# A two-layer attention kernel on eight cores: filler products removed, x loaded with channels on partitions, row maxima in bf16

## The chip, the cores and the metric

The kernel runs on the 8 cores of one Trainium2 chip, each on its own 4 images of 32, without any exchange between cores. The metric is device time in microseconds (us) of the slowest core. Engines: PE is TensorE (PEld its weight load), DVE VectorE, ACT ScalarE, POOL GpSimd, SP SyncE, which here only issues DMAs.

## The reference

Input x is 32 images of 16x16 pixels with 256 channels; the output has the same shape. Cut to what matters here:

```
y = x + conv_attn(group_norm(x))          # 32 groups of 8 channels; shifted 8x8 windows
t = y + causal_attn(layer_norm(y))        # 16 heads of 16, the 256 tokens of an image
t = t + experts(layer_norm(t))            # 8 experts, the best two of each token

conv_attn: q,k,v = xw @ Wq.T, xw @ Wk.T, xw @ Wv.T + bv      # per window, 64 tokens
           logits = unit(q) . unit(k) * scale + 16 * sigmoid(relative bias)
           softmax over the window, masked across the seam; o @ Wo.T + bo
causal_attn: softmax(q k^T / 4, causal) @ v @ w_out           # per image, 256 tokens
group_norm: (g - mean(g)) / sqrt(var(g) + eps), over the pixels and the 8 channels of a group
```

In the code an image is one sequence of 256 tokens, so the causal attention has two blocks of 128 queries per image. A softmax is computed by subtracting an approximate row maximum, which cancels in the quotient; how exactly the maximum is known doesn't matter to the result.

## The kernel before

A core works on two pairs of images (pair 0 and pair 1, 512 tokens each), and everything for both pairs stays in SBUF. The order of the work is written out by hand: `ORDER` (L84) lists for each engine the phases in the order in which that engine executes them, a phase being a name and a pair ("G1.0" is phase G1 of pair 0). Each engine walks its list and runs its part of the phase; `PER` counts which semaphore a phase raises, and `at()` turns "phase X of pair p is done" into a value to wait for. So an engine that waits in one phase holds all its later phases. PSUM is three buffers p0 to p2 of two banks each, handed out in turn in the order of PE's list (`USES`, `assign()`), and two single banks p6 and p7.

The phases that this change and its prediction touch:

- **Loads.** SP issues x of pair 0 in window order (L368, one DMA of 512 KB, tokens on partitions), two pieces of the first weights (L375, 512 KB each, SBUF tile w_raw), x of pair 1 (L371), eight constants and the other weights. ACT issues the two 64 KB constants ident and avg (L433, L434). identb, the identity in bf16, comes with later constants (L378).
- **G1** turns x to channels on partitions: 8 PE transposes (`to_channels`, L1051) into a buffer; ACT copies the two halves to SBUF (L480, L483, tile gn_c); DVE takes the statistics of 4 pieces out of PSUM (L670, L678).
- **G2a, G2b**: two tiny PE products with avg (L1137) average over the 8 channels of a group; DVE and ACT make 1/sqrt from them (L781 to L794, L450, L452); ACT normalizes gn_c in 4 pieces (L490). In ACT's list **P1**, the rounding of the first weights to w_h (L445), stands ahead of G2b; in DVE's list P1, the rest w_l = w_raw - w_h (L661), stands behind G2b.
- **G3x** splits the normalized x in a high and a low part; **G3a to G3d** are the q, k, v products (`high_low`, L1012, three products for one in high precision).
- **M0 to M3** compute window logits in bf16 on PE, and DVE reduces them to row maxima cm (L947). **Mr** turns cm to rows: 16 PE products of cm (128x16) with ident, f32, into p6 (L1297); ACT writes them negated in bf16 as neg (L575). **Ws0 to Ws3** are the logits proper: four products with the mask (L1312), 16 that add the maxima (L1319, bf16, 16 rows by 128 columns, four row groups of the array side by side), 48 of q with k (L1328); ACT takes exponentials (L612), DVE multiplies the bias in (L982).
- **LM1a to LM2c** and **LM1r, LM2r** are the same for the causal attention: products L1237 and L1247, maxima lm by DVE (L941), 12 turning products (L1260), neg (L571); **S10 to S23** are its logits (L1377, L1383, L1388; ACT L594), **V10** and on its products with v (L1406).
- **WOt** turns the window attention's result; ACT (L636) and DVE (L998) take it out in 18 instructions each. **WOp** is its projection; DVE adds it to x (L972). **L1n, L1t**: layer norm and its turn.

**Filler products.** `FILL` (L126) names seven places at which PE issues products that nobody reads, 38 in all, of identb with causal_q over 512 columns (`keep_warm`, L1030), after the wait for a phase's first buffer and ahead of its work:

```
FILL = {("LM1b", 1): 8, ("LM1c", 1): 4, ("LM2a", 0): 12, ("M0", 1): 4, ("M1", 0): 2, ("S10", 0): 2, ("Ws0", 1): 6}
```

Of the kernel before, what the change touches and what calls it, by code (L numbers as in the profile page):

```python
# [70 lines left out]
def places(tp):  # L71
# [3 lines left out]
    for w, wr, wc, rows, cols, r0, c0 in pieces(tp):  # L75
# [10 lines left out]
        G1.0 G2a.0 G2b.0 G1.1 T1.0 G3a.0 G2a.1 T2.0 G2b.1 G3b.0 G3c.0 G3d.0 G3a.1 G3b.1 T3.0 T4.0 T6.0 G4q.0 G4k.0 G3c.1  # L86
        G3d.1 M0.0 M1.0 M2.0 M3.0 Mr.0 Ws0.0 G4q.1 G4k.1 Ws1.0 M0.1 Wv0.0 M1.1 M2.1 Ws2.0 Wv1.0 Ws3.0 M3.1 Wt0.0 Mr.1
        Wt1.0 Wv2.0 Wv3.0 Wt2.0 Wt3.0 WOt.0 Ws0.1 WOp.0 Ws1.1 Wv0.1 Ws2.1 L1t.0 Wt0.1 Wv1.1 Ws3.1 L2.0 Wt1.1 Wv2.1
        LM1a.0 LM1b.0 Wv3.1 Wt2.1 Wt3.1 LM1c.0 WOt.1 LM2a.0 LM1r.0 S10.0 LM2b.0 V10.0 S11.0 LM2c.0 WOp.1 S12.0 V11.0
        S13.0 V12.0 LM2r.0 V13.0 S20.0 LT1.0 S21.0 V20.0 S22.0 V21.0 L1t.1 S23.0 V22.0 V23.0 L2.1 LT2.0 LM1a.1 LM1b.1  # L90
# [5 lines left out]
        G1.0 P1.0 G2b.0 G1.1 G3a.0 G2b.1 T2.0 G3b.0 G3c.0 G3d.0 T2x.0 G3n.0 G3a.1 G3b.1 G4q.0 G4k.0 G3c.1 G3d.1 G4o.0
        Mr.0 G3n.1 Ws0.0 G4q.1 G4k.1 Ws1.0 G4o.1 Wv0.0 Ws2.0 Ws3.0 Wv1.0 Mr.1 Wv2.0 Wv3.0 P2.0 WOt.0 Ws0.1 Ws1.1 L1n.0
        Wv0.1 Ws2.1 L1t.0 Wv1.1 Ws3.1 L2.0 Wv2.1 Wv3.1 WOt.1 LM1r.0 S10.0 S11.0 S12.0 Q1a.0 S13.0 L1n.1 LM2r.0 Q1b.0
        S20.0 S21.0 S22.0 L1t.1 S23.0 Q2a.0 P3.0 Q2b.0 L2.1 LM1r.1 LOt.0 S10.1 S11.1 LM2r.1 S12.1 E1n.0 S13.1 Q1a.1
# [1398 lines left out]
```

## Time and profile before

| | us |
|---|---|
| runs of the kernel before, device time | 291.78, 304.92, 289.97 |
| their median | 291.78 |
| the profiled execution, device time | 289.4 |
| its span on the slowest core (core 1) | 287.6 |
| spans of the 8 cores | 281.9 to 287.6 |
| PE busy on core 1 | 243.7 (85%) |
| DVE busy | 183.2 (64%) |
| ACT busy | 120.7 (42%) |

The execution at 304.92 was a disturbed one and stands here only because the median is over three. Times in the rows are us from the start of core 1's span. In a timeline row the first number is the start, the second the length of the (merged) instructions, x their count, and in brackets the idle time of that engine just before and what ended it. "PEclk" and "clock" are the granted clock of TensorE as a share of 2.4 GHz: 1.00 is 2.4 GHz and 0.50 is 1.2 GHz. A product in plain f32 is two PE instructions, so 16 of them count as x32; in bf16 it is one.

### The profile page before, as it was taken

To read this page: it belongs to the slowest core of one execution; us is meant where nothing else is said; L and a number is where in the kernel's file an instruction comes from. 1 tells how busy PE (TensorE), PEld (TensorE's weight loads), DVE (VectorE), ACT (ScalarE), POOL (GpSimd) and SP (SyncE) were. 2 spreads that over 40 slices of the span, in tenths; PEclk is the share of its full clock that TensorE was granted. 3 is DMA by queue.
4 is the path that set the end of the run, shared out by engine and by line. 5 is a ranking of instruction groups with operands and counts; after the bars stand their busy time and mean duration, and the time that the engine had idled before them with its cause. 6 is when DMAs were issued, how large, how long until landed. Compare 5 with 4: busy or idle time off the path is not lost.

```text
span 287.6 us, 7433 instructions; the slowest of 8 cores (281.9 to 287.6 us)
## 1 busy us (share of the span) xinstructions
PE 243.7 (85%) x3250; PEld 180.1 (63%) x3250; DVE 183.2 (64%) x408; ACT 120.7 (42%) x232; POOL 4.8 (2%) x14
## 2 busy tenths in 40 slices
PE   0479989889876996978989989878989999799995
PEld 0357876466654764856548668534756778568684
DVE  2385889597451498068847412599841597878975
ACT  1455839277345545560343788403466410110000
POOL 4000000000000000000000002000000000000000
PEclk9999999779978899995999999999999999999999
DMA  6896004000000000000000000000000000000101
GB/s 114 239 249 233 2 0 149 2 2 2 5 2 2 0 6 2 2 0 2 2 0 3 2 2 2 0 0 2 2 3 2 0 2 18 21 18 0 36 22 36
DMA packets 5840, 8.56 MB, mean 30 GB/s; under 512 B 1844, under 2 KB 4784, under 8 KB 5552
## 3 DMA queue, kind: packets, MB, share of 16 engines
q1 hardware_dynamic: 5360, 7.93, 9.8%
q8 instruction: 26, 0.43, 0.6%
q10 hardware_dynamic: 288, 0.13, 0.3%
q0 software_dynamic: 160, 0.02, 0.1%
q14 instruction: 6, 0.05, 0.1%
HBM read 7.03 MB, written 1.05 MB: 28 GB/s over the span
## 4 chain that ended last, share of the span: by engine, by line
PE 57%; DVE 25%; ACT 8%; DMA 4%; issue 4%; SPq 0%; DVEq 0%; ACTq 0%
PE p L1012 23%; DVE lm L941 5%; DMA w_raw<-in_w_all 4%; DVE res L722 4%; PE p L1388 3%; PE p L1051 3%; PE p L1030 3%; PE p L1406 3%; PE p L1377 3%; PE p L1328 2%; ACT split_buf L594 2%; DVE cm L947 2%; ACT ring L612 2%; PE p L1312 2%; PE p L1247 2%
## 5 line engine op out<-in xcount | busy, mean ns | idle before, releaser
L722 DVE SCALAR_TENSOR_TENSOR res<-p,gates,res 128x256 f32<-128x256 f32 x64 | 30.8, 483 | 6.7 <-PE p L1012 4.1
L594 ACT ACTIVATE split_buf<-p 128x768 f32<-128x768 f32 x32 | 24.2, 810 | 22.0 <-PE p L1388 20.5
L941 DVE TENSOR_REDUCE lm<-p 128x4 f32<-128x1024 f32 (+1 forms) x24 | 28.0, 1219 | 6.5 <-PE p L1247 6.3
L1012 PE MATMUL p<-w_h 128*128 128x512 f32 x64 | 25.8, 404 | 1.5 <-DVE res L722 1.5
L1012 PE MATMUL p<-w_h,s_h 128*128 128x256 f32 (+1 forms) x80 | 25.3, 317 | 1.8 <-issue 1.8
L612 ACT ACTIVATE ring<-p 64x512 f32<-64x512 f32 x32 | 19.0, 593 | 18.7 <-PE p L1328 18.3
L1012 PE MATMUL p<-w_h,w_l 128*128 128x512 f32 x64 | 25.0, 391 | 0.0
L1012 PE MATMUL p<-w_l,w_h 128*128 128x512 f32 x64 | 24.9, 390 | 0.0
L1012 PE MATMUL p<-w_l,s_h 128*128 128x256 f32 (+1 forms) x80 | 24.8, 310 | 0.0
L1012 PE MATMUL p<-w_h,s_l 128*128 128x256 f32 (+1 forms) x80 | 24.7, 309 | 0.0
L1012 PEld LDWEIGHTS p<-w_h,s_h 128*128 128x128 f32 x80 | 15.6, 194 | 3.6 <-issue 2.3
L1012 PEld LDWEIGHTS p<-w_l,s_h 128*128 128x128 f32 x80 | 15.6, 195 | 0.9
L1012 PEld LDWEIGHTS p<-w_h,s_l 128*128 128x128 f32 x80 | 15.5, 194 | 0.7
L1237 PE MATMUL p<-causal_q,identb 128*128 128x256 bf16 (+1 forms) x48 | 11.3, 334 | 5.5 <-DVE lm L941 2.9
L1012 PEld LDWEIGHTS p<-w_h 128*128 128x128 f32 x64 | 12.0, 188 | 4.8 <-DVE res L722 2.3
L1406 PE MATMUL p<-split_buf,lv 128*17 128x256 f32 (+1 forms) x256 | 13.1, 328 | 1.3 <-ACT split_buf L594 1.3
L1051 PE MATMUL p<-ident,qkf 128*128 128x128 f32 x64 | 9.7, 301 | 5.3 <-DVE qkf L702 3.5
L982 DVE TENSOR_TENSOR ring<-ring,ebias 128x512 f32<-128x512 f32 x16 | 10.6, 687 | 5.1 <-ACT ring L612 5.1
L1012 PEld LDWEIGHTS p<-w_h,w_l 128*128 128x128 f32 x64 | 12.0, 188 | 2.7
L1012 PEld LDWEIGHTS p<-w_l,w_h 128*128 128x128 f32 x64 | 12.0, 188 | 2.2
L947 DVE TENSOR_REDUCE cm<-p 128x8 f32<-128x512 f32 x16 | 10.0, 685 | 3.8 <-PE p L1285 3.8
L989 DVE RECIPROCAL rw<-p 128x16 f32<-128x16 f32 x8 | 2.0, 255 | 15.8 <-PE p L1358 15.8
(241 smaller groups left out, 507.1 us busy)
## 6 DMA issues: line engine op xcount, KB each, us to landing
w_raw<-in_w_all SPq DMA_DIRECT2D x4, 512.0 KB, 9.5
w_raw<-in_w_all SPq DMA_DIRECT2D x2, 1024.0 KB, 11.9
res<-in_x_nat SPq DMA_DIRECT2D x2, 512.0 KB, 4.1
out<-res SPq DMA_DIRECT2D x8, 128.0 KB, 1.7
oT<-in_x_win SPq DMA_DIRECT2D x1, 512.0 KB, 6.2
ring<-in_x_win SPq DMA_DIRECT2D x1, 512.0 KB, 12.7
pick<-in_c_pick SPq DMA_DIRECT2D x1, 128.0 KB, 4.9
ident<-in_c_ident ACTq DMA_DIRECT2D x1, 64.0 KB, 6.4
```

The costliest lines, as they stand in the source:

```text
L594: act.activation(ring_l[:, 2 * (m % 2) + s], pb[b][:].rearrange("p (h c) -> p h c", h=2)[:, :, 0:384], ACT.Exp).then_inc(free[b], 1)
L612: o = act.activation(ring[own, t % 2, 512 * s:512 * s + 512].rearrange("p (n q) -> p n q", q=NW), pb[b][own, :].rearrange("p (n c) -> p n ...
L722: v.scalar_tensor_tensor(res[i][:, t, :], pb[b][:, D * k:D * k + D], gates[i][:, 4, t, e:e + 1], res[i][:, t, :], ALU.mult, ALU.add).then_ ...
L941: v.tensor_reduce(dst, src, AX.X, ALU.max).then_inc(free[b], 1)
L947: v.tensor_reduce(cm[i][:, t, 8 * s:8 * s + 8].rearrange("p (j h) -> p j h", j=2), pb[b][:].rearrange("p (j c) -> p j c", j=2)[:, :, 0:256 ...
L982: v.tensor_tensor(pr, pr, ebias[:, 8 * s:8 * s + 8], ALU.mult).then_inc(S["c_prob"], 1)
L1012: o = pe.matmul(dst, lhs[a](k), rhs[b](k), start=first and n == 0, stop=n == len(terms) - 1, skip_group_check=not first)
L1030: pe.matmul(pb[b][:, 0:512], identb[:], causal_q[:].unsqueeze(1).to_broadcast([P, 4, P]), start=True, stop=True)
L1051: o = pe.transpose(pb[b][:, 512 * ct + P * t:512 * ct + P * t + P], src[:, t, P * ct:P * ct + P], ident[:])
L1237: pe.matmul(bank[-1].rearrange("p (h k) -> p h k", k=keys)[:, :, keys - P:keys], identb[:], causal_q[:].unsqueeze(1).to_broadcast([P, per, ...
L1377: pe.matmul(diagonals, identb[:], causal_k[:].unsqueeze(1).to_broadcast([P, 2, P]), start=True, stop=False, skip_group_check=True)
L1406: o = pe.matmul(dst, lv[i][:, 2 * blk + k0, head(m // 2, m % 2, j), :], ring_l[:, 2 * (m % 2) + j // 2, j % 2, c0:c1], start=k0 == 0, stop ...
```

## The change

- x is stored in DRAM with channels ahead of tokens (`x_chan`, on the host), and each half of it (128 channels) is loaded straight into gn_c. For pair 0 SP loads the second half and ACT the first, both 256 KB; ACT's DMAs are now avg, x's first half, identb, ident, in this order. Pair 1 is one DMA of SP in its old place. Phase G1 is gone from PE's and ACT's lists; DVE's G1 waits for the DMAs and takes its statistics from SBUF.
- cm and lm are bf16, and their turning products use identb.
- `FILL` is empty: none of the 38 products is issued.
- PE's first wait is for identb instead of ident; the two phases that first need ident wait for it themselves.

```diff
-        G1.0 G2a.0 G2b.0 G1.1 T1.0 G3a.0 G2a.1 T2.0 ...
+        G2a.0 G2b.0 T1.0 G3a.0 G2a.1 T2.0 ...
...
-        G1.0 P1.0 G2b.0 G1.1 G3a.0 G2b.1 T2.0 ...
+        P1.0 G2b.0 G3a.0 G2b.1 T2.0 ...
...
-FILL = {("LM1b", 1): 8, ("LM1c", 1): 4, ("LM2a", 0): 12, ("M0", 1): 4, ("M1", 0): 2, ("S10", 0): 2, ("Ws0", 1): 6}
+FILL = {}
...
-        cm = [sb(f"cm{p}", [P, NT, HEADS]) for p in range(PAIRS)]
-        lm = [sb(f"lm{p}", [P, NT, HEADS]) for p in range(PAIRS)]
+        cm = [sb(f"cm{p}", [P, NT, HEADS], BF16) for p in range(PAIRS)]
+        lm = [sb(f"lm{p}", [P, NT, HEADS], BF16) for p in range(PAIRS)]
...
-            sp.dma_start(xw[0], x_win[0]).then_inc(DMA["xwin_loaded"][0], 16)
+            sp.dma_start(gn_c[0][:, 1], x_chan[0, 1]).then_inc(DMA["xchan_loaded"][0], 16)
...
-                    sp.dma_start(xw[1], x_win[1]).then_inc(DMA["xwin_loaded"][1], 16)
+                    sp.dma_start(gn_c[1], x_chan[1].rearrange("c p t -> p c t")).then_inc(DMA["xchan_loaded"][1], 16)
...
         def _(act):
+            act.dma_start(avg[:], c_avg).then_inc(avg_loaded, 16)
+            act.dma_start(gn_c[0][:, 0], x_chan[0, 0]).then_inc(DMA["xchan_loaded"][0], 16)
+            act.dma_start(identb[:], c_identb).then_inc(identb_loaded, 16)
             act.dma_start(ident[:], c_ident).then_inc(ident_loaded, 16)
-            act.dma_start(avg[:], c_avg).then_inc(avg_loaded, 16)
...
-                if phase == "G1":
-
-                    b, c = BUF["G1", i, 0]
-                    wait(act, full[b], c + 1)
-                    act.activation(gn_c[i][:, 0], pc[b][:, 0], ACT.Copy).then_inc(S["gn_raw"], 1)
-
-                    wait(act, S["v_step"], at("v_step", "G1", i, 2))
-                    act.activation(gn_c[i][:, 1], pc[b][:, 1], ACT.Copy).then_inc(S["gn_raw"], 1)
...
-                    b, c = BUF["G1", i, 0]
-                    wait(v, full[b], c + 1)
-                    stats("G1", i, 0, [pc[b][:, n // 2, 256 * (n % 2):256 * (n % 2) + 256] for n in range(4)], mgs[i])
+                    v.wait_ge(DMA["xchan_loaded"][i], 32 if i == 0 else 16)
+                    stats("G1", i, 0, [gn_c[i][:, n // 2, 256 * (n % 2):256 * (n % 2) + 256] for n in range(4)], mgs[i])
...
-            pe.wait_ge(ident_loaded, 16)
+            pe.wait_ge(identb_loaded, 16)
...
-                    pe.wait_ge(DMA["xwin_loaded"][i], 16)
-                    to_channels("G1", i, xw[i])
...
-                            o = pe.matmul(p6[32 * r:32 * r + HEADS, P * k:P * k + P], lm[i][:, t, :], ident[:],
+                            o = pe.matmul(p6[32 * r:32 * r + HEADS, P * k:P * k + P], lm[i][:, t, :], identb[:],
...
-                            o = pe.matmul(p6[32 * r:32 * r + HEADS, P * t:P * t + P], cm[i][:, t, :], ident[:],
+                            o = pe.matmul(p6[32 * r:32 * r + HEADS, P * t:P * t + P], cm[i][:, t, :], identb[:],
```

## Rows read from the trace of the kernel before

**Rows 1.** The page, part 4: the chain that ended last, by engine and by line.
```profile
PE 57%; DVE 25%; ACT 8%; DMA 4%; issue 4%; SPq 0%; DVEq 0%; ACTq 0%
```
**Rows 2.** Cores: span and mean granted TensorE clock, two of the eight.
```profile
core 0: 287.2 us, clock 0.950
...
core 5: 281.9 us, clock 0.987
```
**Rows 3.** DMA issues: KB each, us from issue to landing.
```profile
oT<-in_x_win SPq DMA_DIRECT2D x1, 512.0 KB, 6.2
...
ident<-in_c_ident ACTq DMA_DIRECT2D x1, 64.0 KB, 6.4
```
**Rows 4.** Timeline of the first 20 us.
```profile
9.17 1.43 DVE L670 BATCH_NORM_STATS2 st<-p 128x6 f32<-128x256 f32 x4 [6.26 <-PE p L1051]
...
10.80 0.28 DVE L678 BATCH_NORM_AGGREGATE mg<-st 128x2 f32<-128x6 f32 x3
...
11.95 1.06 ACT L445 ACTIVATE w_h<-w_raw 128x1024 fp32r<-128x1024 f32 x1 [1.39 <-DMA w_raw<-in_w_all]
...
12.33 0.59 PE L1137 MATMUL p<-mg,avg 128*128 128x4 f32 x2 [3.20 <-DMA avg<-in_c_avg]
...
13.64 1.06 ACT L445 ACTIVATE w_h<-w_raw 128x1024 fp32r<-128x1024 f32 x1 [0.64 <-DMA w_raw<-in_w_all]
...
14.72 0.21 ACT L450 ACTIVATE sm<-sm 128x4 f32<-128x4 f32 x1
...
19.59 0.77 PE L1012 MATMUL p<-w_h,s_h 128*128 128x512 f32 x1 [1.75 <-issue]
```
**Rows 5.** Chain of waits in order of time: start us, us, what; around both Mr.
```profile
54.30 1.94 PE p L1297 x32
56.27 0.60 ACT neg L575
...
60.38 1.52 PE p L1051 x8
...
82.48 1.84 PE p L1297 x32
```
**Rows 6.** PE's timeline, two products around Ws0.0.
```profile
56.14 1.65 PE L1312 MATMUL p<-reg_q,reg_k 128*128 128x512 bf16 x4
57.73 0.40 PE L1319 MATMUL p<-neg,pick 16*128 16x128 bf16 x16
```
**Rows 7.** Timelines of PE, DVE and ACT from 91 to 103 us, around Ws0.1.
```profile
92.81 2.53 PE L1030 MATMUL p<-causal_q,identb 128*128 128x512 bf16 x6
...
95.20 2.32 DVE L998 TENSOR_TENSOR s_l<-p,s_h 128x128 fp32r<-128x128 f32 x18 [4.04 <-ACT s_h L636]
...
97.98 2.43 ACT L612 ACTIVATE ring<-p 64x512 f32<-64x512 f32 x4 [2.81 <-PE p L1328]
...
100.44 0.69 DVE L982 TENSOR_TENSOR ring<-ring,ebias 128x512 f32<-128x512 f32 x1 [0.46 <-ACT ring L612]
```
**Rows 8.** Timelines of PE and DVE from 137 to 144 us, around LM2a.0 and S10.0.
```profile
137.59 2.76 PE L1030 MATMUL p<-causal_q,identb 128*128 128x512 bf16 x12 [0.30 <-DVE lm L941]
...
142.97 0.60 PE L1377 MATMUL p<-causal_k,identb 128*128 128x256 bf16 x4
...
139.47 2.32 DVE L998 TENSOR_TENSOR s_l<-p,s_h 128x128 fp32r<-128x128 f32 x18 [0.81 <-ACT s_h L636]
141.85 2.36 DVE L941 TENSOR_REDUCE lm<-p 128x8 f32<-128x1024 f32 x2
```
**Rows 9.** Timelines of DVE and ACT: maxima of pair 1, and exponentials at 66.56.
```profile
186.95 4.62 DVE L941 TENSOR_REDUCE lm<-p 128x4 f32<-128x1024 f32 x4 [0.36 <-PE p L1247]
...
66.56 2.42 ACT L612 ACTIVATE ring<-p 64x512 f32<-64x512 f32 x4 [1.60 <-PE p L1328]
```
**Rows 10.** Windows of 10 us: busy us of PE, PEld, DVE, ACT, POOL, then PEclk.
```profile
130.00:140.00 10.00, 9.24 (x114) 5.91 (x115) 8.04 (x14) 2.78 (x20) 0.00 (x0) 0.70 0.01 2
140.00:150.00 10.00, 8.63 (x144) 4.96 (x142) 6.51 (x20) 3.13 (x5) 0.00 (x0) 1.00 0.01 2
```

More of the change, by code:

```diff
@@ L85 @@
 "tensor": """
[L86 to L90, printed above, removed]
@@ L91 @@
-        LM1c.1 LM2a.1 LM2b.1 LM1r.1 LM2c.1 LOt.0 S10.1 LM2r.1 S11.1 LOp.0 V10.1 S12.1 V11.1 S13.1 V12.1 E1a.0 V13.1
-        S20.1 LT1.1 S21.1 E1b.0 S22.1 V20.1 V21.1 E1c.0 S23.1 X0.0 E2t.0 V22.1 V23.1 E2s.0 LT2.1 X1.0 LOt.1 X2.0 LOp.1
-        X3.0 X4.0 E1a.1 X5.0 E1b.1 X6.0 E1c.1 X0.1 X7.0 E2t.1 X1.1 E2s.1 X2.1 X3.1 X4.1 X5.1 X6.1 X7.1
+        G2a.0 G2b.0 T1.0 G3a.0 G2a.1 T2.0 G2b.1 G3b.0 G3c.0 G3d.0 G3a.1 G3b.1 T3.0 T4.0 T6.0 G4q.0 G4k.0 G3c.1 G3d.1
+        M0.0 M1.0 M2.0 M3.0 Mr.0 Ws0.0 G4q.1 G4k.1 Ws1.0 M0.1 Wv0.0 M1.1 M2.1 Ws2.0 Wv1.0 Ws3.0 M3.1 Wt0.0 Mr.1 Wt1.0
@@ new lines @@
+        Wv2.0 Wv3.0 Wt2.0 Wt3.0 WOt.0 Ws0.1 WOp.0 Ws1.1 Wv0.1 Ws2.1 L1t.0 Wt0.1 Wv1.1 Ws3.1 L2.0 Wt1.1 Wv2.1 LM1a.0
+        LM1b.0 Wv3.1 Wt2.1 Wt3.1 LM1c.0 WOt.1 LM2a.0 LM1r.0 S10.0 LM2b.0 V10.0 S11.0 LM2c.0 WOp.1 S12.0 V11.0 S13.0
+        V12.0 LM2r.0 V13.0 S20.0 LT1.0 S21.0 V20.0 S22.0 V21.0 L1t.1 S23.0 V22.0 V23.0 L2.1 LT2.0 LM1a.1 LM1b.1 LM1c.1
+        LM2a.1 LM2b.1 LM1r.1 LM2c.1 LOt.0 S10.1 LM2r.1 S11.1 LOp.0 V10.1 S12.1 V11.1 S13.1 V12.1 E1a.0 V13.1 S20.1 LT1.1
+        S21.1 E1b.0 S22.1 V20.1 V21.1 E1c.0 S23.1 X0.0 E2t.0 V22.1 V23.1 E2s.0 LT2.1 X1.0 LOt.1 X2.0 LOp.1 X3.0 X4.0
@@ L94 @@
+        E1a.1 X5.0 E1b.1 X6.0 E1c.1 X0.1 X7.0 E2t.1 X1.1 E2s.1 X2.1 X3.1 X4.1 X5.1 X6.1 X7.1
     """,
     "scalar": """
[L96 to L99, printed above, removed]
@@ L100 @@
-        E1a.0 Q1b.1 S20.1 S21.1 E1b.0 S22.1 E1c.0 Q2a.1 S23.1 E2t.0 Q2b.1 LOt.1 E1n.1 E1a.1 E1b.1 E1c.1 E2t.1
+        P1.0 G2b.0 G3a.0 G2b.1 T2.0 G3b.0 G3c.0 G3d.0 T2x.0 G3n.0 G3a.1 G3b.1 G4q.0 G4k.0 G3c.1 G3d.1 G4o.0 Mr.0 G3n.1
+        Ws0.0 G4q.1 G4k.1 Ws1.0 G4o.1 Wv0.0 Ws2.0 Ws3.0 Wv1.0 Mr.1 Wv2.0 Wv3.0 P2.0 WOt.0 Ws0.1 Ws1.1 L1n.0 Wv0.1 Ws2.1
+        L1t.0 Wv1.1 Ws3.1 L2.0 Wv2.1 Wv3.1 WOt.1 LM1r.0 S10.0 S11.0 S12.0 Q1a.0 S13.0 L1n.1 LM2r.0 Q1b.0 S20.0 S21.0
+        S22.0 L1t.1 S23.0 Q2a.0 P3.0 Q2b.0 L2.1 LM1r.1 LOt.0 S10.1 S11.1 LM2r.1 S12.1 E1n.0 S13.1 Q1a.1 E1a.0 Q1b.1
@@ L160 @@
     "gn_mean": dict(G1=4), "gn_dev": dict(G2a=1), "gn_seed": dict(G2b=1), "gn_scale": dict(G2b=1),
-    "gn_norm": dict(G2b=4), "gn_raw": dict(G1=2), "xparts": dict(G3x=4), "x_half": {f"X{n}": 1 for n in range(8)},
+    "gn_norm": dict(G2b=4), "xparts": dict(G3x=4), "x_half": {f"X{n}": 1 for n in range(8)},
     "qk_sq": dict(G3a=1, G3b=1, G3c=1, G3d=1), "qk_ss": dict(G3s=1), "qk_seed": dict(G3n=1), "qk_unit": dict(G3n=2),
@@ L665, in stats @@
             def stats(phase, i, n, groups, mv):
-                for k in ((2, 3, 0, 1) if phase == "G1" else range(4)):
-                    if phase == "G1" and k == 0:
-                        wait(v, S["gn_raw"], at("gn_raw", "G1", i, 1))
+                for k in range(4):
                     v.bn_stats(st6[:, k, :], groups[k]).then_inc(v_step, 1)
                 wait(v, v_step, at("v_step", phase, i, n + 4))
-                if phase == "G1":
-                    wait(v, S["gn_raw"], at("gn_raw", "G1", i, 2))
-                    v.memset(carrier[:], 0.0).then_inc(free[BUF["G1", i, 0][0]], 1)
-                else:
-                    v.memset(carrier[:], 0.0)
+                v.memset(carrier[:], 0.0)
                 for k in range(4):
@@ L1141, in run @@
                     b, c = BUF[phase, i, 0]
+                    wait(pe, free[b], c)
+                    keep_warm(phase, i, b)
                     pe.wait_ge(w_low, 2)
                     wait(pe, S["xparts"], at("xparts", "G3x", i, 2 if t < 2 else 4))
-                    wait(pe, free[b], c)
                     high_low(pb[b][:, 0:512], tile((s_h[i], s_l[i]), t), weights(W_CQK, W_CV))
@@ L1442 @@
     tokens = x.reshape(IMAGES, SIDE * SIDE, D)
[L1443 removed]
+    x_chan = host(tokens[:, order].reshape(CORES, PAIRS, TOK, CT, P).transpose(0, 1, 3, 4, 2))
     x_nat = tokens.reshape(CORES, PAIRS, TOK, D)
```

31 lines of the change are left out of this document (14 added, 17 removed).

## The prediction

> **What bounds the kernel now.** I read the chain that ended last first [rows 1]: 57% of it is PE, 25% DVE, 8% ACT. So the kernel changes its limit from stage to stage, and each edit must be priced in its own stage, by the wait that ends last there. Then the cores [rows 2]: the spans differ by 5.3 us although the work is the same, and the granted clock differs with them. Core 0 at 0.950 stood (1 - 0.950) x 2 x 287.2 = 28.7 us at 1.2 GHz, core 5 at 0.987 only 7.3 us. That is 5.3 us of span for 21.4 us at half clock: about 0.25 us lost for each us. This is my price for the clock. Then the timelines around each edit [rows 4, 6 to 9].
>
> All terms are for core 1 of the profiled execution: 287.6 us of span, 1.8 us around it, 289.4 us. The undisturbed executions of before are 289.4, 289.97 and 291.78, mean 290.4; the median of the three runs (291.78) is 2.4 us above the profiled one. I add the sum to 290.4. A measurement of this kernel can tell about 2% from no change.
>
> **The start: x straight onto channels.** What goes are 8 PE transposes and two ACT copies for each pair. None of it sets the end: in pair 0 the statistics are done at 11.08 (10.80 + 0.28), but the averaging product G2a.0 starts only at 12.33, released by the DMA of avg [rows 4]. Beside that runs the weights' path: the second piece is there at 13.64, rounded at 14.70, and only then is ACT free for the Ln at 14.72, as P1 stands ahead of G2b in its list. From G2a.0 to that Ln it takes 14.72 - 12.33 = 2.4 us, so both paths meet there.
>
> What comes in its place? The landings show how two queues share the DMA engines. ident, 64 KB and first of ACT's queue, took 6.4 us, as long as the 512 KB of x that are first of SP's [rows 3]. avg, second of ACT's, let PE go at 12.33, just behind the first weight piece, second of SP's, at 11.95 [rows 4]. So the n-th DMA of the one queue lands with the n-th of the other, however small. After the change avg is first and cheap, but the second of ACT's is now half of x: it lands with the first weight piece, and I take 11.9. All four statistics wait for both halves: 11.08 - 9.17 = 1.9 us for them [rows 4], so G2a.0 can start at 13.8 in place of 12.33. identb, third of ACT's, comes with the second weight piece at 13.6 and is just hidden by this (DVE and ACT have nothing else to do then; PE's whole list stands behind that wait, but its first work is G2a.0). Ln then comes at 16.2, DVE's w_l and the products of G3a.0 (19.59 before [rows 4]) follow as before: **+1.5 us**. From below: 0, if the half lands as early as x does now (6.9), since then the weights hold Ln at 14.7 as now. No gain, as nothing brings the weights earlier: ahead of the second piece lie as many bytes as before, within 64 KB in 1.6 MB. From above: +3.2, if the half lands only with the second piece (13.6 + 1.9 = 15.5). I take +1.5, the pairing that the rows show.
>
> A sentence of the Trainium skill bears on this, in its page "Trainium Kernel Development and Optimization", section "Key Constraints": DMAs issued from SP, ACT and POOL run on the same 16 DMA engines and interleave, and issuing from several saves only the issue time. By that rule splitting x over two queues gains nothing, and the rows of ident and avg say the same; a reader who expected each half to land in half the time would have put this term at 0.
>
> In pair 1 the removed work lies behind others: DVE takes its statistics only after G3x.0, and PE's next step, G2a.1, comes behind G3a.0 in its list. 0.
>
> **Maxima in bf16.** Mr.0 takes 1.94 us and Mr.1 1.84 us on the chain [rows 5], 32 instructions each. In bf16 they are 16. No row has this product in bf16; the nearest is the adding of the maxima, 16 bf16 products of 128 columns in four groups of the array, 0.40 us at full clock [rows 6]; both Mr run at 1.2 GHz on this core (the four mask products behind Mr.0 take 1.65 us [rows 6], 0.41 us for 512 columns each), so I take 0.5 us. Saved: 1.4 us each. Bounds: half of them if an instruction costs what it did (-1.9 for both), all of them at most (-3.8), and 0 if what follows waits for something else. Behind Mr.0 stand ACT's neg at 56.27 and, through DVE's norm, the turning of q for pair 1 at 60.38 [rows 5]: these move the full 1.4. But PE's own next work, 1.65 us of mask products [rows 6], stood beside neg and still stands ahead of the adding: Ws0.0 gains less. I take -1.1 for Mr.0 and -1.4 for Mr.1, behind which PE, ACT and PE alternate: **-2.5 us**. The four turns of lm save about 0.4 us each, but I count 0: LM1r.0 stands in front of S10.0, which waits for DVE (below), and the maxima of pair 1 run on DVE without a gap over 0.36 us [rows 9]. Rounding cm and lm to bf16 costs DVE nothing that I can see: it still reads the same f32 from PSUM.
>
> **The 38 fillers.** Whether one costs time depends on what is late at its place.
> - Ws0.1, six in 2.5 us [rows 7]. They stand between the turning for WOt and the logits, and the buffers are free: without them the logits start 2.3 us earlier. The four mask products then run at half clock, 1.7 us in place of 0.86, so the exponentials come at 96.5, not 97.98. DVE is busy with WOt until 97.5 (95.20 + 2.32), and its second multiplication, now 100.44 behind ACT, follows at 98.9: -1.5. If DVE were later: -0.9; at most -2.3.
> - LM2a.0 and S10.0, fourteen, 2.76 + 0.6 us [rows 8]. S10.0's first buffer is free when DVE ends WOt at 141.8, its second when DVE has the first maximum, at 143.0. PE gets there at 142.97 with the fillers. Without them it waits for the same DVE: -0.2, at most -0.5.
> - LM1b.1 and LM1c.1, twelve. DVE then runs maxima without end; only its one gap of 0.36 us at 186.95 [rows 9] closes: -0.4.
> - M0.1, four. The second half of M0.1 waits for ACT's exponentials of 66.56 anyway (first pair out at 67.8) [rows 9]: -0.1, at most -0.9. M1.0, two: DVE runs maxima there too: 0.
> Together **-2.2 us**.
>
> **The clock.** Fillers also keep TensorE busy. From 130 to 140 the granted clock is 0.70, in spite of PE busy for 9.24 us; from 140 to 150, behind the twelve of LM2a.0, it is 1.00 [rows 10]. Without them PE would stand still for most of 139 to 143, and the stage behind it, logits and exponentials in turn, would start at 1.2 GHz. The same can happen at LM1b.1, where DVE is the limit and a slower PE costs less, and elsewhere with the shorter Mr. I take 6 us more at half clock on the slowest core: 6 x 0.25 = **+1.5 us**. Bounds: 0, and +5 (20 us).
>
> The Trainium skill's page "TensorE: Matmul & The Clock Gate", section "Why this matters for your kernels", asks to keep TensorE busy without gaps, or it falls back to half rate: it speaks against emptying `FILL`. By that alone each of the seven places would lose clock, which is the third rival below; the row of 130 to 140 shows that busy time alone doesn't keep it, so I price only part of it.
>
> **Sum.** +1.5 - 2.5 - 2.2 + 1.5 = -1.7 us. 290.4 - 1.7 = **288.7 us**.
>
> **The rivals.**
> 1. The start isn't later (the half lands early) and the clock holds: -2.5 - 2.2 = -4.7, **285.7 us**. For it: most of pair 1's maxima stage has gaps already and holds the clock. Against it: the pairing of the queues in rows 3 and 4.
> 2. The fillers were all on the path, as a chain that runs through them would have it: twelve took 2.76 us [rows 8], so 38 are 8.7 us, and -8.7 - 2.5 + 1.5 = -9.7, **280.7 us**. Against it: the DVE times at 143.0 and 186.95 [rows 8, 9].
> 3. Slower: the clock. Behind LM2a.0's place and in the maxima of pair 1, stretches at 1.2 GHz follow each other, since a slower PE leaves longer gaps to its partners. It decides from the point where it eats the other three terms, -3.2: 3.2 / 0.25 = 13 us more at half clock. With 25 us: +6.3 - 3.2 = +3.1, **293.5 us**.
>
> **How the numbers follow.** My forecast 0.5 (own range 286.5 to 291), rival 1 0.2, rival 2 0.08, rival 3 0.22 (291 to 297). The range that leaves out 2 in 10 goes from rival 1 with its larger bounds, 284.0, to most of rival 3, 295.5. Faster by over 2% means below 285.9: rival 2 and a third of rival 1, 0.15. Slower by over 2%, above 297.6: the end of rival 3, with room for what I don't see, 0.10. Within 2%: 0.75.
>
> **What would show it.** Right at the start: G2a.0 at 13.5 to 14.3, released by statistics that waited for x_chan, and G3a.0's products at about 21. Wrong: G2a.0 before 11, or identb as its releaser. Right in the maxima: L1297 with 16 instructions in 0.4 to 0.7 us. Right in the fillers: the exponentials of Ws0.1 about 1.5 us closer to the end of WOt's turning; S10.0 as far behind DVE's WOt as now. The clock: the mean over cores 0.01 lower or so; 0.04 lower is rival 3. The forecast is wrong if the start is earlier than now, or if S10.0 moves by more than 1 us against WOt.

## The result, and the profile after

| | before | after |
|---|---|---|
| median device time, us | 291.1 | 297.19 |
| profiled execution, span of the slowest core, us | 287.6 (core 1) | 295.9 (core 5) |
| spans of the 8 cores, us | 281.9 to 287.6 | 287.8 to 295.9 |
| granted clock of the 8 cores | 0.950 to 0.987 | 0.890 to 0.934 |
| at half clock, mean of the cores, us | 17 | 53 |
| PE products, slowest core | 3250 | 3116 |

The changed kernel is slower: 1.025 of before, 95% interval 1.020 to 1.031. Ratios here and below compare only executions in which neither die of the chip was disturbed: two of four of after, one of six of e2 (not the profiled one) and two of five of e4, hence intervals of unequal width and a ratio that is not that of the medians. The forecast was 288.7 us with a range up to 295.5; 297.2 lies above it. The last two rows of the table tell most of it: PE has 134 products less to do, and spends 36 us more at 1.2 GHz. (Half clock is worked out as in the prediction, (1 - clock) x 2 x span, for each core.)

The chain that ended last has moved towards PE [rows 1: 57% PE, 25% DVE], from the page of the changed kernel, part 4:

```profile
PE 61%; DVE 21%; ACT 9%; DMA 3%; issue 3%; ACTq 0%; DVEq 0%
```

Cores after, the shortest span and the longest [rows 2]:

```profile
core 3: 287.8 us, clock 0.934
...
core 5: 295.9 us, clock 0.890
```

38.0 us at half clock on core 3, 65.1 on core 5: 8.1 us of span for 27.1 us, 0.30 for each. The price of 0.25 that the prediction read from before holds about; the amount does not.

The start, core 5 after, timeline [rows 4]:

```profile
9.57 1.06 ACT L445 ACTIVATE w_h<-w_raw 128x1024 fp32r<-128x1024 f32 x1 [5.67 <-DMA w_raw<-in_w_all]
9.77 1.40 DVE L660 BATCH_NORM_STATS2 st<-ow 128x6 f32<-128x256 f32 x4 [6.85 <-DMA ow<-in_x_chan]
...
11.31 0.28 DVE L664 BATCH_NORM_AGGREGATE mg<-st 128x2 f32<-128x6 f32 x3
...
11.74 0.56 PE L1118 MATMUL p<-mg,avg 128*128 128x4 f32 x2 [11.74 <-DMA identb<-in_c_identb]
...
14.10 0.20 ACT L450 ACTIVATE sm<-sm 128x4 f32<-128x4 f32 x1 [1.84 <-DVE sm L777]
...
19.01 0.77 PE L997 MATMUL p<-w_h,s_h 128*128 128x512 f32 x1 [4.10 <-DVE s_l L787]
```

ACT's half of x lands with the first weight piece: the statistics that wait for the one start 0.2 us behind the rounding that waits for the other. The Ln no longer waits for the weights; it waits for the statistics' chain. G2a.0 is released by identb, 0.15 us after the statistics' end (11.31 + 0.28). That costs nothing on this core: on cores 6 and 7, where the statistics release it, it starts 0.15 us behind them too. On cores 2 and 3 it starts 2.1 and 2.3 us behind them, held by identb.

The turning of the maxima, PE and ACT after [rows 5, 6]:

```profile
54.63 0.60 PE L1279 MATMUL p<-identb,cm 128*16 128x128 bf16 x16 [0.85 <-issue]
...
55.17 1.89 PE L1294 MATMUL p<-reg_q,reg_k 128*128 128x512 bf16 x4
55.28 0.60 ACT L567 ACTIVATE neg<-p 128x512 bf16<-128x512 f32 x1 [4.61 <-PE p L1279]
...
82.48 0.60 PE L1279 MATMUL p<-identb,cm 128*16 128x128 bf16 x16
```

Mr is 16 instructions in 0.60 us, where it was 32 in 1.94 and 1.84.

Around Ws0.1 after, timelines of PE, DVE and ACT [rows 7]:

```profile
90.19 1.03 PE L1294 MATMUL p<-reg_q,reg_k 128*128 128x512 bf16 x4
...
92.52 2.32 DVE L983 TENSOR_TENSOR s_l<-p,s_h 128x128 fp32r<-128x128 f32 x18 [3.38 <-ACT s_h L628]
92.99 2.41 ACT L604 ACTIVATE ring<-p 64x512 f32<-64x512 f32 x4 [0.50 <-PE p L1310]
...
94.90 1.04 PE L1057 MATMUL p<-bias,halves 128*128 128x512 f32 x2 [2.00 <-DVE s_l L983]
```

The exponentials start 0.5 us behind the start of DVE's half of WOt in place of 2.8. But PE, done with the logits early, now stands 2.00 us in front of WOp.0 (L1057) until DVE has ended WOt.

Around LM2a.0 and S10.0 after, timeline [rows 8]:

```profile
140.60 2.32 DVE L983 TENSOR_TENSOR s_l<-p,s_h 128x128 fp32r<-128x128 f32 x18 [0.80 <-ACT s_h L628]
...
140.99 0.34 PE L1242 MATMUL p<-identb,lm 128*16 128x128 bf16 x12
...
142.84 2.34 DVE L926 TENSOR_REDUCE lm<-p 128x8 bf16<-128x1024 f32 x2
...
142.98 0.61 PE L1359 MATMUL p<-causal_k,identb 128*128 128x256 bf16 x2 [1.64 <-DVE s_l L983]
...
144.11 0.61 PE L1359 MATMUL p<-causal_k,identb 128*128 128x256 bf16 x2 [0.52 <-DVE lm L926]
...
147.23 0.61 PE L1219 MATMUL p<-causal_q,identb 128*128 128x256 bf16 x2 [0.36 <-ACT split_buf L586]
```

S10.0 starts 0.06 us behind DVE's WOt (140.60 + 2.32) where before it was 1.18 behind it [rows 8]. In front of it PE stands 1.64 us, and then in turn with DVE and ACT. What that does is in the windows, core 5 after [rows 10]; the columns are busy us of PE, PEld, DVE, ACT, POOL, then the granted clock:

```profile
140.00:150.00 10.00, 7.48 (x91) 3.81 (x90) 5.98 (x22) 2.57 (x9) 0.00 (x0) 0.65 0.00 0
150.00:160.00 10.00, 9.64 (x66) 7.68 (x67) 3.31 (x3) 1.51 (x2) 0.00 (x0) 0.50 0.01 2
...
190.00:200.00 10.00, 7.19 (x63) 3.14 (x62) 7.92 (x8) 0.04 (x1) 0.00 (x0) 0.71 0.01 2
200.00:210.00 10.00, 8.76 (x98) 5.18 (x100) 8.80 (x8) 2.88 (x4) 0.00 (x0) 0.61 0.00 0
```

In before, 140 to 150 was at 1.00. After, the clock of this core falls at 142.9, behind the 1.64 us without products, and PE stays at 1.2 GHz until 160.0, through S10.0, S11.0 and nearly all of WOp.1. The second place is the maxima of pair 1; DVE's timeline there [rows 9]:

```profile
190.79 4.62 DVE L926 TENSOR_REDUCE lm<-p 128x8 bf16<-128x1024 f32 x4 [0.72 <-PE p L1229]
195.71 2.35 DVE L926 TENSOR_REDUCE lm<-p 128x4 bf16<-128x1024 f32 x2 [0.30 <-PE p L1229]
199.12 2.36 DVE L926 TENSOR_REDUCE lm<-p 128x8 bf16<-128x1024 f32 x2 [1.05 <-PE p L1229]
```

DVE, which had one gap of 0.36 us here, now waits for a PE at half clock several times.

**Where the time went, stage by stage.** One core misleads, since each core falls to half clock at other times. So the timelines of all eight cores of one execution of each kernel, the profiled one, are cut at the same eight events, and each cell is the mean of the eight cores: us, and behind the stroke the us of it at half clock (from the clock records). These records begin only at 18.6 to 29.2 us, so the 0 in a means that there are none: on core 1 of before, products of 256 columns take 0.42 us ahead of its first record at 23.3 and 0.28 behind it. The stages: **a** start to G3a.0's first product; **b** to ACT's negation behind Mr.0; **c** to the one behind Mr.1; **d** to WOp.0's first product; **e** to the negation behind LM1r.0; **f** to pair 1's first causal maximum; **g** to its last; **h** to the end. The kernels e1 to e11 are those of the next section.

| | a | b | c | d | e | f | g | h | sum |
|---|---|---|---|---|---|---|---|---|---|
| before | 17.8/0 | 36.4/0.7 | 27.2/4.4 | 13.8/5.6 | 45.5/5.5 | 41.5/0.0 | 13.3/0.4 | 90.1/0.5 | 285.6/17 |
| after | 19.6/0 | 35.6/1.0 | 27.3/8.6 | 12.2/4.1 | 44.5/12.8 | 47.4/11.5 | 14.6/11.0 | 91.2/4.4 | 292.3/53 |
| e1 | 19.3/0 | 35.5/0.2 | 27.1/8.1 | 13.0/7.5 | 44.6/6.0 | 42.4/1.3 | 13.7/4.3 | 91.6/5.4 | 287.3/33 |
| e2 | 17.8/0 | 36.5/1.8 | 27.6/6.6 | 12.2/2.2 | 44.3/10.2 | 46.0/8.5 | 14.9/10.5 | 90.2/1.1 | 289.3/41 |
| e3 | 19.2/0 | 35.5/1.3 | 27.5/9.9 | 13.0/8.8 | 45.4/10.2 | 42.3/0.9 | 14.6/10.5 | 91.1/3.9 | 288.6/46 |
| e4 | 18.9/0 | 36.1/2.4 | 27.8/10.4 | 12.6/6.4 | 43.5/10.7 | 46.3/8.5 | 13.8/4.7 | 90.9/3.4 | 289.7/47 |
| e5 | 17.6/0 | 35.2/0.4 | 27.0/7.4 | 13.0/7.6 | 45.1/7.7 | 42.6/1.7 | 13.8/4.5 | 91.5/5.0 | 285.8/34 |
| e6 | 19.1/0 | 36.2/0.5 | 27.3/4.3 | 11.4/0.4 | 45.2/6.4 | 41.5/0.0 | 13.7/2.3 | 90.1/0.5 | 284.5/14 |
| e7 | 15.7/0 | 36.3/0.8 | 27.1/4.2 | 11.6/1.3 | 45.5/7.7 | 41.8/0.0 | 13.6/2.0 | 90.1/0.5 | 281.8/17 |
| e8 | 18.0/0 | 36.9/2.0 | 27.7/6.5 | 13.3/3.9 | 45.7/6.8 | 41.6/0.0 | 13.5/1.6 | 90.1/0.5 | 286.8/21 |
| e9 | 15.9/0 | 36.7/1.4 | 27.0/3.9 | 11.5/0.9 | 46.4/9.6 | 41.8/0.0 | 13.7/2.2 | 90.1/0.8 | 283.2/19 |
| e10 | 16.3/0 | 35.5/0.3 | 28.8/9.9 | 11.5/0.9 | 45.3/6.0 | 41.8/0.0 | 13.9/3.3 | 90.1/1.0 | 283.1/21 |
| e11 | 17.8/0 | 36.5/0.7 | 27.2/4.4 | 13.8/5.6 | 44.2/9.0 | 45.8/8.1 | 13.5/1.6 | 90.0/0.3 | 288.9/30 |

From before to after: +1.8 in a, -0.8 in b, +0.1 in c, -1.6 in d, -1.0 in e, then **+5.9 in f**, +1.3 in g and +1.1 in h, together the 6.7 of the sum, but for rounding. Stage f, behind the place of LM2a.0's fillers, is the loss. Not all of its 5.9 is clock. Stage e ends with ACT's negation, which now comes 1.0 earlier, but the second half of S10.0 still starts as soon as DVE has its first maximum, about 0.1 us behind it in both kernels. So it stands 2.8 us behind the negation in place of 0.5. From that second half to pair 1's first maximum it takes 44.6 us in place of 41.0, with 10.7 at half clock in place of 0 (means of the eight cores).

### The profile page after: what moved, and what is told of

Same layout as the page of the kernel before. It is cut to its first block, busy times and chain, and to the rows that moved or that the text cites. A ratio compares the mean times of both kernels' runs of the same rounds, so it can differ in the third digit from the quotient of the medians.

```text
span 295.9 us, 7154 instructions; the slowest of 8 cores (287.8 to 295.9 us)
## 1 busy us (share of the span) xinstructions
PE 245.4 (83%) x3116; PEld 181.8 (61%) x3116; DVE 183.4 (62%) x408; ACT 118.0 (40%) x228; POOL 4.8 (2%) x14
## 4 chain that ended last, share of the span: by engine, by line
PE 61%; DVE 21%; ACT 9%; DMA 3%; issue 3%; ACTq 0%; DVEq 0%
PE p L997 25%; DVE lm L926 4%; PE p L1310 4%; PE p L1370 4%; DVE res L708 3%; DMA identb<-in_c_identb 3%; PE p L1388 3%; PE p L1294 3%; PE p L1035 3%; PE p L1359 3%; ACT ring L604 3%; PE p L1229 2%; ACT split_buf L586 2%; PE p L1219 2%; PE p L1340 2%
## 5 line engine op out<-in xcount | busy, mean ns | idle before, releaser
L926 DVE TENSOR_REDUCE lm<-p 128x4 bf16<-128x1024 f32 (+1 forms) x24 | 28.2, 1218 | 10.5 <-PE p L1229 10.3
L997 PE MATMUL p<-w_h,s_h 128*128 128x256 f32 (+1 forms) x80 | 27.0, 338 | 4.1 <-DVE s_l L787 4.1
L604 ACT ACTIVATE ring<-p 64x512 f32<-64x512 f32 x32 | 18.9, 592 | 23.2 <-PE p L1310 22.9
L997 PE MATMUL p<-w_l,s_h 128*128 128x256 f32 (+1 forms) x80 | 26.4, 329 | 0.0
L997 PE MATMUL p<-w_h,s_l 128*128 128x256 f32 (+1 forms) x80 | 26.2, 328 | 0.0
L997 PEld LDWEIGHTS p<-w_h,s_h 128*128 128x128 f32 x80 | 17.3, 216 | 6.0 <-issue 4.7
L1219 PE MATMUL p<-causal_q,identb 128*128 128x256 bf16 (+1 forms) x48 | 13.7, 381 | 7.4 <-DVE lm L926 5.3
L997 PEld LDWEIGHTS p<-w_l,s_h 128*128 128x128 f32 x80 | 17.3, 216 | 1.1
L997 PEld LDWEIGHTS p<-w_h,s_l 128*128 128x128 f32 x80 | 17.1, 214 | 0.8
L1388 PE MATMUL p<-split_buf,lv 128*17 128x256 f32 (+1 forms) x256 | 13.8, 340 | 1.8 <-ACT split_buf L586 1.8
L1359 PE MATMUL p<-causal_k,identb 128*128 128x256 bf16 x64 | 11.7, 301 | 2.6 <-DVE s_l L983 1.6
L967 DVE TENSOR_TENSOR ring<-ring,ebias 128x512 f32<-128x512 f32 x16 | 10.5, 685 | 4.5 <-ACT ring L604 4.5
L932 DVE TENSOR_REDUCE cm<-p 128x8 bf16<-128x512 f32 x16 | 10.4, 686 | 4.0 <-PE p L1267 4.0
```

The lines of the kernel that those rows point to most:

```text
L604: o = act.activation(ring[own, t % 2, 512 * s:512 * s + 512].rearrange("p (n q) -> p n q", q=NW), pb[b][own, :].rearrange("p (n c) -> p n ...
L926: v.tensor_reduce(dst, src, AX.X, ALU.max).then_inc(free[b], 1)
L967: v.tensor_tensor(pr, pr, ebias[:, 8 * s:8 * s + 8], ALU.mult).then_inc(S["c_prob"], 1)
L997: o = pe.matmul(dst, lhs[a](k), rhs[b](k), start=first and n == 0, stop=n == len(terms) - 1, skip_group_check=not first)
L1219: pe.matmul(bank[-1].rearrange("p (h k) -> p h k", k=keys)[:, :, keys - P:keys], identb[:], causal_q[:].unsqueeze(1).to_broadcast([P, per, ...
L1359: pe.matmul(diagonals, identb[:], causal_k[:].unsqueeze(1).to_broadcast([P, 2, P]), start=True, stop=False, skip_group_check=True)
```

## The experiments

The theory (C): the loss is the clock, and the emptied `FILL` costs it, above all at LM2a.0 and S10.0. The rival (M): the bf16 turning and the later start cost it, and the fillers matter little. "Mean span" below is the mean over all cores of the timed executions that the comparison uses; it scatters less than the time, which hangs on the one slowest core.

**e1: all fillers back, the rest of the change kept.**

```diff
-FILL = {}
+FILL = {("LM1b", 1): 8, ("LM1c", 1): 4, ("LM2a", 0): 12, ("M0", 1): 4, ("M1", 0): 2, ("S10", 0): 2, ("Ws0", 1): 6}
```

> The changed kernel with all 38 filler products back; x on channels and the bf16 maxima stay. Theory C (the loss is clock, and the missing fillers cause it): the time falls from 1.025 of before to 0.99 to 1.00, the mean granted clock over the cores rises from 0.91 to 0.96 or more, and the stage from LM1r.0's negation to the first maximum of pair 1 falls from 47.4 us (mean of cores) back to about 41.5. Rival M (the shorter turning products in bf16 and the later start cost the clock): it stays at 1.015 to 1.025 with a clock under 0.93.

Measured: 1.010 of before (1.006 to 1.015), mean clock 0.945, mean span 286.6 against 284.5. Most of the loss is gone, and f is 42.4. Clock and time stopped short of the 0.96 and the 0.99 to 1.00 expected: 1% stays that fillers alone don't explain. Both theories had a share, C the larger one. (The changed kernel's code multiplies identb with itself in the fillers, where before has causal_q, in the same shape; so do e3, e4, e6, e7, e9 and e10. In e6 stage f is 41.5/0.0 with them, as in before.)

**e2: the kernel before, fillers removed and nothing else.** The diff is that of `FILL` in the change.

> The kernel before with the 38 filler products removed and nothing else. Theory C: 1.02 to 1.03 of before, clock about 0.91. Rival M: 0.99 to 1.005, clock 0.95 or more.

Measured: 1.034 (1.016 to 1.052), clock 0.924; f 46.0, g 14.9. Theory C. The interval is wide, as the ratio rests on one execution, but 1 lies outside it: without the fillers alone, the kernel is slower.

**e3: after, with only the fillers of LM2a.0 and S10.0 back.**

```diff
-FILL = {}
+FILL = {("LM2a", 0): 12, ("S10", 0): 2}
```

> The changed kernel with only the fourteen fillers of LM2a.0 and S10.0 back. Theory C with its place at S10.0: the stage from LM1r.0's negation to pair 1's first maximum goes from 47.4 us to about 41.5 with no half clock in it, and the time falls by some 5 us to about 1.005 of before; pair 1's maxima stay as slow as they are. If the clock is lost by something spread over the whole kernel: under 2 us gained.

Stage f fell from 47.4 to 42.3 and its half clock from 11.5 to 0.9 us; g stayed at 14.6, as expected. Windows of its slowest core, core 3:

```profile
130.00:140.00 10.00, 7.90 (x170) 4.64 (x154) 8.69 (x11) 3.09 (x6) 0.00 (x0) 0.66 0.01 2
140.00:150.00 10.00, 8.93 (x100) 4.82 (x98) 7.96 (x25) 3.17 (x20) 0.00 (x0) 1.00 0.01 2
150.00:160.00 10.00, 8.92 (x124) 6.61 (x128) 5.64 (x5) 2.45 (x4) 0.00 (x0) 1.00 0.01 2
```

The stretch ahead is as cold as ever, the two behind are at full clock. The time is less clear: 1.022 (1.003 to 1.040) where 1.005 was expected. The mean span is 288.8, 3.1 us under the 291.9 of after (which ran on another chip), but in three of four executions one core stood 4 to 5 us above the mean. In the profiled one that is core 3, and it lost the time in stage c: 32.5 us, 25.6 of it at half clock, where the other cores took 25.2 to 27.8. M0.1, without its four fillers, lies in c; but so it does in after and e2, where no core does this, and why one core does stays open.

**e4: after, with only the fillers of LM1b.1 and LM1c.1 back.**

```diff
-FILL = {}
+FILL = {("LM1b", 1): 8, ("LM1c", 1): 4}
```

> The changed kernel with only the twelve fillers of LM1b.1 and LM1c.1 back. Theory C: the maxima of pair 1 fall from 14.6 us (mean of cores) to about 13.3 and the half clock in them goes, the stage of S10.0 stays at about 47: 1.5 us less, 1.02 of before. If fillers there also carry the clock into later stages: up to 3 us less.

Stage g fell from 14.6 to 13.8 and its half clock from 11.0 to 4.7; f stayed at 46.3. So the places act locally. The time itself missed and tells little: 1.039 (1.021 to 1.056), against 1.02 expected, with a mean span of 289.8 and a slowest core at 296 to 298 (in the profiled execution core 3 again, with 32.5 us in c).

**e11: the kernel before, without the fillers of LM2a.0 and S10.0 only.** This turns e3 round.

```diff
-FILL = {("LM1b", 1): 8, ("LM1c", 1): 4, ("LM2a", 0): 12, ("M0", 1): 4, ("M1", 0): 2, ("S10", 0): 2, ("Ws0", 1): 6}
+FILL = {("LM1b", 1): 8, ("LM1c", 1): 4, ("M0", 1): 4, ("M1", 0): 2, ("Ws0", 1): 6}
```

> The kernel before without the fourteen fillers of LM2a.0 and S10.0, all else kept. The prediction's term: 0.2 to 0.5 us less there. Theory C: the stage from LM1r.0's negation to pair 1's first maximum goes from 41.5 to 45 to 47 us with 7 to 12 us at half clock, mean of cores of the span 3 to 5 us up, 1.010 to 1.018 of before.

Measured: 1.013 (1.007 to 1.019), mean span 288.3 against 285.6; f 45.8 with 8.1 us at half clock. The mean span rose by a little less than the 3 to 5 us expected. Stage e got 1.3 us shorter, but that is no gain: the second half of S10.0, which waits for DVE, starts 46.4 us behind WOp.0's first product in place of 46.0. From there to pair 1's first maximum it takes 43.5 us in place of 41.0, with 7.9 at half clock in place of 0. Windows of its slowest core, core 3:

```profile
140.00:150.00 10.00, 7.58 (x102) 4.21 (x102) 5.79 (x22) 2.91 (x12) 0.00 (x0) 0.71 0.01 2
150.00:160.00 10.00, 9.43 (x130) 6.81 (x122) 6.14 (x9) 2.69 (x4) 0.00 (x0) 0.95 0.01 2
```

Fourteen products, 3.4 us of PE's time, are worth 2.7 us of span.

**e5 and e6: the two other parts alone, in the kernel before.** They ask where the 1% of e1 comes from.

```diff
 # e5, and cm and lm in BF16; Mr waits for the constants with identb
-    ... cm[i][:, t, :], ident[:], ...     and     lm[i][:, t, :], ident[:], ...
+    ... cm[i][:, t, :], identb[:], ...    and     lm[i][:, t, :], identb[:], ...
 # e6: the changed kernel with FILL of before, cm and lm in f32, turned by ident
```

> The kernel before with only the maxima in bf16 and turned by identb; all fillers and the old load of x stay. By the prediction's term: 2.5 us less, 0.99 of before. Theory B (the shorter turning products leave TensorE standing still longer, and the clock takes the gain back): mean over the cores of the span within 1 us of before (284.6), half clock 10 us or more above before's 16, with pair 1's window logits and pair 1's causal maxima as the places. Rival X (the 2 us that the changed kernel with all fillers still lost come from the later start alone): span 2 us under before's, half clock as before.

> The kernel before with only the new load of x; fillers and f32 maxima stay. By the prediction's term: 1.5 us more. Theory B: 1.5 us more with the half clock of before (about 16 us, mean of cores). Rival X: 2 us more or above, with half clock up to 30.

e5: 1.0005 (0.998 to 1.003), half clock 32 against 18.5 us, mean span 285.7 against 285.9. Mr.0's gain is there (b -1.2), then c gains only 0.2 with 3 us more at half clock, and f, g and h lose 1.1, 0.5 and 1.4. Theory B: the forecast 2.5 us do not come, and half clock has risen where the gain was lost.

e6: 0.995 (0.992 to 0.998), faster, against both theories. Stage a is 1.3 us longer, as expected, half clock 15. But stage d fell from 13.8 to 11.4 with six fillers still in it. Nothing of the load of x lies there, and it is the stage in which the prediction had put 1.5 us on the fillers of Ws0.1. The cause is visible in PE's timeline in before, core 0:

```profile
82.85 0.77 PE L1344 MATMUL p<-ring,lv 64*17 64x64 f32 x59 [0.89 <-ACT oT L624]
84.82 0.40 PE L1344 MATMUL p<-ring,lv 64*17 64x64 f32 x5 [1.20 <-issue]
```

Inside the 64 products of Wv3.0, between the 59th and the 60th, PE stands for 1.20 us and nothing that the profile shows holds it ("issue"). It stands there on 7 of 8 cores, 0.6 to 1.3 us, and on none in e6. Core 7, which doesn't stand, takes 11.4 us in stage d with its six fillers, as e6 does; the other seven cores of before take 13.3 to 15.4, part of it at half clock.

**e8: the kernel before, two fillers less at M1.0.** Is it the place in PE's program (P), or something that the edits of the fillers or of x do (F)?

```diff
-... ("M0", 1): 4, ("M1", 0): 2, ("S10", 0): 2, ...
+... ("M0", 1): 4, ("S10", 0): 2, ...
```

> The kernel before with only the two fillers of M1.0 removed. In before PE stands for 0.6 to 1.3 us, with nothing that it waits for, inside the last 64 products of L1344 (Wv3.0) on 7 of 8 cores, and the stage behind it, from Mr.1's negation to WOp.0, takes 13.8 us (mean of cores) with 5.6 us at half clock; every kernel with a shorter PE program ahead of that place has no such standstill. Theory P (its place in PE's program makes it, and any few instructions less remove it): standstill gone on all cores, the stage at 11.4 to 12.2, the time 1 to 2 us less, 0.994 to 0.997. Rival F (the stage got shorter because Ws0.1's six fillers went or because the load of x moved): standstill and 13.8 stay, 0.998 to 1.002.

P fell as it was worded: two instructions less don't remove the standstill. But it has moved, core 0 of e8:

```profile
84.27 0.79 PE L1344 MATMUL p<-ring,lv 64*17 64x64 f32 x61 [0.88 <-ACT oT L624]
86.08 0.29 PE L1344 MATMUL p<-ring,lv 64*17 64x64 f32 x3 [1.03 <-issue]
```

Between the 61st and the 62nd: two fewer ahead, two products later. In e2, with six fillers less ahead of it, it has left the 64 and stands in front of the transposes behind them, core 0 of e2:

```profile
84.72 0.82 PE L1344 MATMUL p<-ring,lv 64*17 64x64 f32 x64 [0.88 <-ACT oT L624]
86.47 1.03 PE L1358 MATMUL p<-ident,oT 128*128 128x128 f32 x8 [0.92 <-issue]
```

Counted from the start of the program, as the trace lists PE's instructions (weight loads and waits too), 2,236 of them lie ahead of it in before, in e8 and in e11, and 2,235 in e2: one place in the stream, whatever stands there. In e6 no such gap shows; there PE waits 0.90 us for DVE at about that place anyway. So P holds in a better form: the place in the stream makes it, and an edit moves which work it hits.

e8's time went the other way: 1.007 (1.004 to 1.010), mean span 286.9 against 285.6, with 1.3 us more at half clock in b, 2.1 in c. Two small products at M1.0, costed at 0, were worth 1.3 us of mean span.

**e7: the load of x, mended.** The base is e6. All of x goes first in SP's queue, identb is waited for at G3a.0, and ACT takes Ln and Exp ahead of the rounding.

```diff
-            sp.dma_start(gn_c[0][:, 1], x_chan[0, 1])...
+            sp.dma_start(gn_c[0], x_chan[0].rearrange("c p t -> p c t"))...
-            act.dma_start(gn_c[0][:, 0], x_chan[0, 0])...
-            pe.wait_ge(identb_loaded, 16)                  # PE's first wait
-        P1.0 G2b.0 G3a.0 G2b.1 ...
+        G2s.0 P1.0 G2b.0 G3a.0 G2s.1 G2b.1 ...             # G2s: Ln and Exp of G2b
+                    pe.wait_ge(identb_loaded, 16)          # in G3a
```

> As the kernel with only the new load of x, but all of x stands first in SP's queue as one DMA, identb is waited for at G3a.0 only, and ACT takes the Ln and Exp of the group norm of either pair before it rounds the first weights. By the pairing of the queues x lands with avg at about 7, so statistics end near 9, and the Ln comes before the second weight piece: G3a.0's first product at 16.5 to 17.5 (mean of cores; 17.8 in before, 19.5 after the change), and 1 to 2 us under before, 0.993 to 0.997. If identb or the weights hold G3a.0 all the same: as before.

Measured: **0.983 (0.980 to 0.987)**, 285.7 us, the fastest kernel here: 1.7% under before, 4% under after by the two ratios. G3a.0 starts at 15.7, earlier than expected. Timeline of core 5:

```profile
6.79 0.56 PE L1117 MATMUL p<-mg,avg 128*128 128x4 f32 x2 [6.79 <-DVE mg L664]
...
9.15 0.20 ACT L449 ACTIVATE sm<-sm 128x4 f32<-128x4 f32 x1 [5.65 <-DVE sm L777]
...
11.43 1.06 ACT L444 ACTIVATE w_h<-w_raw 128x1024 fp32r<-128x1024 f32 x1 [0.54 <-DMA w_raw<-in_w_all]
...
12.39 2.06 ACT L482 ACTIVATE ow<-ow,sm 128x256 f32<-128x256 f32 x4
...
14.96 0.77 PE L996 MATMUL p<-w_h,s_h 128*128 128x512 f32 x1 [1.26 <-DVE s_l L787]
```

G2a.0 waits for the statistics alone, and the Ln is done before the second weight piece is rounded. Of the mean span's 4.3 us under before (281.6 against 285.9), the stages give 2.1 to the start and 2.2 to stage d, where the standstill no longer hits. The first half was planned; the second is luck of where that place falls.

**e9: e7 without the six fillers of Ws0.1.**

```diff
-... ("S10", 0): 2, ("Ws0", 1): 6}
+... ("S10", 0): 2}
```

> The kernel with x first (0.983 of before) without the six fillers of Ws0.1. The prediction's term: 1.5 us less in the stage from Mr.1's negation to WOp.0, from 11.6 to about 10.1, and 0.978. Theory P: that term was the standstill and not the fillers; the stage stays at 11.5 to 12.2, the time at 0.983 to 0.987.

Measured: 0.998 (0.995 to 1.000), mean span 283.1 against e7's 281.6. Stage d is 11.5 against 11.6: these fillers cost nothing there, since WOp.0 waits for DVE's WOt. Theory P was right on the stage, but both forecasts of the time (0.978, and 0.983 to 0.987) missed: without the fillers the kernel is slower than e7. Stage e got 0.9 longer with 1.9 us more at half clock.

**e10: e7 with Mr.0 alone in bf16.**

```diff
-... cm[i][:, t, :], ident[:], ...
+... cm[i][:, t, :], (ident if i else identb)[:], ...       # cm of pair 0 in BF16
```

> The kernel with x first, and of the maxima only pair 0's window maxima (Mr.0) in bf16. Theory B (Mr.0's gain is real, the loss of bf16 sits in pair 1 and the causal maxima): the stage from G3a.0 to Mr.0's negation falls from 36.3 to 35.2 and nothing is given back, 0.979. Rival: the clock takes it back in the next stages (27.1 becomes 28), 0.983.

Measured: 0.991 (0.988 to 0.995), worse than e7. b falls by 0.8, and c rises from 27.1 to 28.8 with 9.9 us at half clock in place of 4.2. The rival, and more than it: theory B's guess that Mr.0's part of the gain is safe has fallen.

## Why the prediction was wrong

**The step that failed is the clock's:** "I take 6 us more at half clock on the slowest core: 6 x 0.25 = +1.5 us. Bounds: 0, and +5 (20 us)." The mechanism was named and the price of 0.25 for each us about right (0.30 in after), but the amount was 36 us on the mean core (44 from the slowest core of before to that of after) and lay above the upper bound of 20. At 0.25 to 0.30 the 36 are an estimated 9 to 11 us against the 1.5 in the sum. It was the third rival, with 36 us in place of its 25: 22 of them in the two places that it gave (f and g), the rest mostly in e, c and h.

The prediction read rows 10 and drew the wrong weight from them: it saw that the clock was 0.70 from 130 to 140 and 1.00 behind the twelve fillers, and went on to cost the twelve by the wait that ends last at their own place. What they bought lay behind them: e11 and e3 show that the same fourteen products decide whether stage f has 0 to 1 or 8 to 12 us at half clock. The sentence of the Trainium skill, page "TensorE: Matmul & The Clock Gate", section "Why this matters for your kernels", that gaps between TensorE's products cost its full rate, spoke against the change. e2 and e11 agree with it (1.034 and 1.013), and in e8 and e9 the half clock rose as well without the fillers of M1.0 and of Ws0.1 (18 to 22 us, and 16 to 19 from e7 to e9).

The other terms:

- **Start, +1.5: measured +1.8** (stage a). The pairing of the two queues held: x's half came with the first weight piece: on all eight cores the statistics start 0.2 to 0.3 us behind that piece's rounding. A sign that the prediction gave for being wrong came too: identb, not the statistics, released G2a.0 on six of eight cores. On four of them it cost under 0.3 us, as "just hidden" has it; on cores 2 and 3 about 2 us.
- **Mr.0, -1.1: measured -0.8** in b (e5: -1.2). **Mr.1, -1.4: 0.** The product itself shrank as priced (0.60 us for 1.84), but stage c got no shorter; in after and in e5 its half clock rose from 4.4 to 8.6 and 7.4. The gain was gone, in e5 alone as well (1.0005).
- **Ws0.1, -1.5: stage d shows -1.6, for another reason.** e9 gives 0.1 for these fillers. The logits' exponentials did come earlier, by 2.3 us against DVE's WOt, but WOp.0 waits for WOt itself. What left stage d was the standstill inside Wv3.0, with part of the half clock around it. The prediction had no such row, and that its number fits here is luck.
- **LM2a.0 and S10.0, -0.2: nothing gained at the place.** The first half of S10.0 moved by 1.1 us against WOt, which the prediction had named as a sign of being wrong; the second half waited for DVE's first maximum, as it had said. From WOp.0's first product to that half it took 47.3 us in place of 46.0 (46.4 in e11). Behind it, to pair 1's first maximum, it took 3.6 us more, with 10.7 us at half clock.
- **LM1b.1 and LM1c.1, -0.4: +1.3** in g. DVE is not the only limit there once PE is at half clock; with these fillers back, 0.8 of it went (e4).
- **M0.1 and M1.0, -0.1:** M1.0's two alone are worth 1.3 us of mean span (e8). M0.1's four were not tried alone.

Which property of the gaps makes the clock fall was not taken apart: no kernel put a pure wait in the place of fillers, and none changed their size. That the fillers' presence decides it is shown for LM2a.0 with S10.0 (e3, e11) and for LM1b.1 with LM1c.1 (e4). For M1.0 and Ws0.1 the kernels without them are slower (e8, e9), but the stages where they lose are read from one execution each. Why the same kernel has 6.8 us at half clock in stage f on some cores and 17.1 on others (the clock records of after) stays open.
